# A second PSUM bank for x positions, three clamp and weight buffers, two units of lead, and the sum of the two weighted products on GpSimd

## The edit

Units are prepared two ahead (AHEAD = 2), with a second bank for x positions (it takes the place of the small bank ps_def) and three clamp and weight buffers in place of two. GpSimd adds the two products of each unit, and its memsets of the second pair's fields move into the woven order. A scene has to be ready one unit earlier.

```diff
--- before.py
+++ after.py
@@ -151,7 +151,7 @@
         if units == len(UNITS):
             return False
 
-        scene = BATCHES[UNITS[min(units + 1, len(UNITS) - 1)][0]][0]
+        scene = BATCHES[UNITS[min(units + AHEAD, len(UNITS) - 1)][0]][0]
         return opened.get(("scene",) + SCENES[scene]) == STEPS["scene"]
 
     while units < len(UNITS):
@@ -183,6 +183,7 @@
 
 
 RING = 4
+AHEAD = 2
 FIELD_DMAS = 5
 
 
@@ -250,12 +251,12 @@
         tab = sb("tab", [128, len(SCENES), 2, NC])
 
 
-        early = sb("early", [128, 15 * NMAX + 2 * BCOLS * C])
-        clamp_x = early[:, 0:4 * NMAX].rearrange("p (s k n) -> p s k n", s=2, k=2)
-        weight_y = early[:, 4 * NMAX:8 * NMAX].rearrange("p (s j n) -> p s j n", s=2, j=2)
-        sums = early[:, 8 * NMAX:14 * NMAX].rearrange("p (g n) -> p g n", g=2 * ROUND)
-        samp_t = early[:, 14 * NMAX:15 * NMAX]
-        samp_s = early[0:H, 15 * NMAX:].rearrange("p (i n) -> p i n", i=2)
+        early = sb("early", [128, 19 * NMAX + 2 * BCOLS * C])
+        clamp_x = early[:, 0:6 * NMAX].rearrange("p (s k n) -> p s k n", s=AHEAD + 1, k=2)
+        weight_y = early[:, 6 * NMAX:12 * NMAX].rearrange("p (s j n) -> p s j n", s=AHEAD + 1, j=2)
+        sums = early[:, 12 * NMAX:18 * NMAX].rearrange("p (g n) -> p g n", g=2 * ROUND)
+        samp_t = early[:, 18 * NMAX:19 * NMAX]
+        samp_s = early[0:H, 19 * NMAX:].rearrange("p (i n) -> p i n", i=2)
 
         US = max(6 * ROW + PAIRS * NB * 32 * C + KW * PB * ZP + OFILLS * 4 * PH + NB * ROW,
                  12 * ROW + NG * 2 * PH + 61 * C + IMG)
@@ -306,9 +307,8 @@
         k_x = take(128, CFILLS * RPX).rearrange("p (r n) -> p r n", r=CFILLS)
 
         ring = [ctx.enter_context(nc.psum_tensor(f"ring{i}", [128, 512], F32)) for i in range(RING)]
-        ps_x, ps_y, ps_acc = (ctx.enter_context(nc.psum_tensor(n, [128, 512], F32))
-                              for n in ("ps_x", "ps_y", "ps_acc"))
-        ps_def = ctx.enter_context(nc.psum_tensor("ps_def", [128, 32], F32))
+        *ps_x, ps_y, ps_acc = (ctx.enter_context(nc.psum_tensor(n, [128, 512], F32))
+                               for n in ("ps_x0", "ps_x1", "ps_y", "ps_acc"))
 
         x_in = [sem("x_in0"), sem("x_in1")]
         early_in = sem("early_in")
@@ -463,10 +463,33 @@
             for br in range(NB):
                 nc.gpsimd.memset(field[0][br][64:128, :], 1.0).then_inc(ones_ready, 1)
                 pool.wait_ge(ones_ready, br + 1)
-            pool.wait_ge(map_ready[1], PAIRS)
-            for br in range(NB):
-                nc.gpsimd.memset(field[1][br][64:128, :], 1.0).then_inc(ones_ready, 1)
-                pool.wait_ge(ones_ready, NB + br + 1)
+
+            added = [0]
+
+            def stage(name, th=0, br=0, b=0):
+                if name == "pha" and th == PAIRS - 1:
+                    for _ in range(STEPS[name] - 1):
+                        yield
+                    pool.wait_ge(map_ready[1], PAIRS)
+                    wait(pool, summed, added[0])
+                    for k in range(NB):
+                        nc.gpsimd.memset(field[1][k][64:128, :], 1.0).then_inc(ones_ready, 1)
+                        pool.wait_ge(ones_ready, NB + k + 1)
+                yield
+
+            def unit(s):
+                size = columns(UNITS[s][0])[1]
+                for _ in range(2):
+                    evacuated(pool, fill())
+                group = s // ROUND
+                wait(pool, folded, group - 1)
+                wait(pool, summed, s)
+                added[0] = s + 1
+                nc.gpsimd.tensor_tensor(sums[:, group % 2 * ROUND + s % ROUND, 0:size],
+                                        weight_y[:, s % (AHEAD + 1), 0, 0:size],
+                                        weight_y[:, s % (AHEAD + 1), 1, 0:size], ALU.add).then_inc(summed, 1)
+
+            program(stage, unit=unit)
 
         @block.sync
         def _(sp):
@@ -595,7 +618,7 @@
 
             pe.wait_ge(cleared, 2)
             pe.wait_ge(setup_dve, 1)
-            nc.tensor.matmul(ps_def[:, 0:1], ones[:, :], small[:, 0:1], start=True, stop=True)\
+            nc.tensor.matmul(ps_x[1][:, 0:1], ones[:, :], small[:, 0:1], start=True, stop=True)\
                 .then_inc(setup_sum, 1)
 
             def stage(name, th=0, br=0, b=0):
@@ -786,9 +809,9 @@
                 px = field[th][br][0:ONE_ROW + 1, b * IPX + lo:b * IPX + lo + size]
                 if axis == 0:
                     pe.wait_ge(scene_in[BATCHES[i][0]], 16 * FIELD_DMAS)
-                    wait(pe, clamp_a_ready, s)
-                    wait(pe, clamp_b_ready, s)
-                    nc.tensor.matmul(ps_x[:, 0:size], x_sel[:, tap * 128:(tap + 1) * 128], px,
+                    wait(pe, clamp_a_ready, s - 1)
+                    wait(pe, clamp_b_ready, s - 1)
+                    nc.tensor.matmul(ps_x[s % 2][:, 0:size], x_sel[:, tap * 128:(tap + 1) * 128], px,
                                      start=True, stop=True).then_inc(px_full, 1)
                 else:
                     wait(pe, relu_ready, 2 * s)
@@ -826,24 +849,25 @@
                 if s == 0:
 
                     pe.wait_ge(consts_in, 16 * CONSTS)
-                    place(s, 0)
-                    place(s, 1)
+                    for n in range(AHEAD):
+                        place(n, 0)
+                        place(n, 1)
                 pe.wait_ge(tab_ready, 2 * scene + 2)
-                if s + 1 < len(UNITS):
-                    place(s + 1, 0)
+                if s + AHEAD < len(UNITS):
+                    place(s + AHEAD, 0)
                 for j in range(2):
                     n = fill()
                     bank = free(pe, n)
                     pe.wait_ge(clamp_a_ready, s + 1)
                     nc.tensor.matmul(bank[:, 0:size], tab[:, scene, 0, j * 128:(j + 1) * 128],
-                                     clamp_x[:, s % 2, 0, 0:size], start=True, stop=False)
+                                     clamp_x[:, s % (AHEAD + 1), 0, 0:size], start=True, stop=False)
                     pe.wait_ge(clamp_b_ready, s + 1)
                     nc.tensor.matmul(bank[:, 0:size], tab[:, scene, 1, j * 128:(j + 1) * 128],
-                                     clamp_x[:, s % 2, 1, 0:size], start=False, stop=True)\
+                                     clamp_x[:, s % (AHEAD + 1), 1, 0:size], start=False, stop=True)\
                         .then_inc(ring_full[n % RING], 1)
                     if j == 0:
-                        if s + 1 < len(UNITS):
-                            place(s + 1, 1)
+                        if s + AHEAD < len(UNITS):
+                            place(s + AHEAD, 1)
                         if s and s % ROUND == 0:
                             weighted_sum(s // ROUND - 1)
                 if s == len(UNITS) - 1:
@@ -1037,14 +1061,14 @@
             def steps_of(s):
                 size = columns(UNITS[s][0])[1]
                 act.wait_ge(clamp_a_ready, s + 1)
-                steps = clamp_x[:, s % 2, 1, 0:size]
-                link(nc.scalar.activation(steps, ps_x[:, 0:size], ACT.Relu, bias=y_bias[:, 2:3], scale=-1.0))
+                steps = clamp_x[:, s % (AHEAD + 1), 1, 0:size]
+                link(nc.scalar.activation(steps, ps_x[s % 2][:, 0:size], ACT.Relu, bias=y_bias[:, 2:3], scale=-1.0))
                 nc.scalar.activation(steps, steps, ACT.Relu, bias=ones[:, 0:1], scale=-1.0).then_inc(clamp_b_ready, 1)
 
                 act.wait_ge(py_full, s + 1)
-                wait(act, summed, s - 1)
+                wait(act, summed, s - AHEAD)
                 for j in range(2):
-                    nc.scalar.activation(weight_y[:, s % 2, j, 0:size], ps_y[:, 0:size], ACT.Relu,
+                    nc.scalar.activation(weight_y[:, s % (AHEAD + 1), j, 0:size], ps_y[:, 0:size], ACT.Relu,
                                          bias=y_bias[:, j:j + 1]).then_inc(relu_ready, 1)
 
             def copy_out(i):
@@ -1068,9 +1092,10 @@
                 for _ in range(2):
                     fill()
                 if s == 0:
-                    steps_of(s)
-                if s + 1 < len(UNITS):
-                    steps_of(s + 1)
+                    for n in range(AHEAD):
+                        steps_of(n)
+                if s + AHEAD < len(UNITS):
+                    steps_of(s + AHEAD)
                 if s > TAPS and s % TAPS == CLOSE - 1:
                     copy_out(s // TAPS - 1)
                 if s == len(UNITS) - 1:
@@ -1118,7 +1143,7 @@
                 step(v.tensor_scalar(small[:, 7:8], bnp[:, 2:3], small[:, 4:5], None, ALU.mult))
                 step(v.tensor_tensor(bn_bias[:, :], bnp[:, 1:2], small[:, 7:8], ALU.subtract))
                 dve.wait_ge(setup_sum, 1)
-                step(v.tensor_scalar(bn_scale[:, :], ps_def[:, 0:1], small[:, 4:5],
+                step(v.tensor_scalar(bn_scale[:, :], ps_x[1][:, 0:1], small[:, 4:5],
                                      1.0 / (B * C * C * TAPS) / LEVELS, ALU.mult, ALU.mult))
 
```

(19 more changed lines are left out.)

## The computation

```python
def deform_conv(x, wp, bp, wc):
    offset = conv2d(x, wp, 1) + bp[None, :, None, None]
    xpad = jnp.pad(x, ((0, 0), (0, 0), (1, 1), (1, 1)))
    ...
    p = p0[None] + p_n[None, :, None, None] + offset
    ...
    g_lt = (1 + (qltx - px)) * (1 + (qlty - py))
    g_rb = (1 - (qrbx - px)) * (1 - (qrby - py))
    ...
    xo = g_lt[:, None] * gather(qltx, qlty) + g_rb[:, None] * gather(qrbx, qrby) + g_lb[:, None] * gather(qltx, qrby) + g_rt[:, None] * gather(qrbx, qlty)
    xo = xo.reshape(b, c, h, w, KS, KS).transpose(0, 1, 2, 4, 3, 5).reshape(b, c, h * KS, w * KS)
    return conv2d(xo, wc, 1, stride=KS)

xf = jnp.fft.rfft2(x, axes=(2, 3))
amp, pha = jnp.abs(xf), jnp.angle(xf)
amp3 = deform_conv(amp, wp_a, bp_a, wc_a)
pha3 = deform_conv(pha, wp_p, bp_p, wc_p)
...
xr = jnp.abs(jnp.fft.irfft2(out_c, s=(H, W), axes=(2, 3)))
return conv2d(xr, w0, s0 // 2) + b0[None, :, None, None]
```

## Baseline

| | us |
|---|---|
| median of 3 runs (lowest, highest) | 1526.46 (1523.54, 1529.48) |
| profiled execution: its own time | 1525.51 |
| span of the slowest core, which the profile shows | 1523.7 |
| TensorE busy | 1285.9 (84%) |
| VectorE busy | 910.4 (60%) |
| ScalarE busy | 817.5 (54%) |
| GpSimd busy | 16.5 (1%), 19 instructions |
| the add of a unit on VectorE (L1384), 288 times | 167.8, mean 582 ns |
| TensorE waits at L791 for L1042, by stretch: 200 to 400 us | 37.7 |
| 400 to 600 us | 9.6 |
| 600 to 800 us | 41.8 |
| 800 to 1000 us (longest 11.6) | 32.6 |
| 1000 to 1200 us | 3.2 |
| 1200 to 1400 us (longest 12.3) | 20.8 |
| TensorE busy of 200 us, 400 to 600 and 600 to 800 us | 190.4 and 156.4 |

### Its profile

The page is one execution under the profiler, slowest core; times in us unless marked ns, Lnnn a source line. Parts: engine busy times, 40 slices in busy tenths (PEclk is TensorE's granted clock), DMA queues, the critical chain, the costliest instruction groups (busy, mean ns, idle before and its releaser), DMA issues. The chain is left out here.

```text
span 1523.7 us, 17619 instructions; the slowest of 8 cores (1516.9 to 1523.7 us)
## 1 busy us (share of the span) xinstructions
PE 1285.9 (84%) x5766; PEld 659.0 (43%) x5766; DVE 910.4 (60%) x1580; ACT 817.5 (54%) x1484; POOL 16.5 (1%) x19
## 2 busy tenths in 40 slices
PE   3773997787889999977675989999999599999958
PEld 2741443333445455433332444555444244444434
DVE  6536457777775454677774566556356456565652
ACT  2443664546566566545544565566266356666632
POOL 2000000000001000000000000000000000000000
PEclk9786999999999999999998999999999899999978
DMA  5200000000000000000002000000000200000000
GB/s 134 85 11 7 1 13 9 9 2 8 2 2 3 1 13 3 13 9 8 9 2 62 13 3 2 2 3 2 22 2 2 55 2 2 2 2 4 2 13 22
DMA packets 18051, 21.41 MB, mean 14 GB/s; under 512 B 10110, under 2 KB 15026, under 8 KB 17836
## 3 DMA queue, kind: packets, MB, share of 16 engines
q1 hardware_dynamic: 17964, 20.29, 5.2%
HBM read 10.03 MB, written 8.14 MB: 12 GB/s over the span
## 5 line engine op out<-in xcount | busy, mean ns | idle before, releaser
L1378 DVE SCALAR_TENSOR_TENSOR early<-early,ring 128x392 f32<-128x392 f32 (+1 forms) x576 | 327.0, 575 | 350.9 <-PE ring L841 290.1
L838 PE MATMUL ring<-early,tab 128*128 128x392 f32 (+1 forms) x1152 | 514.9, 529 | 0.0
L841 PE MATMUL ring<-early,tab 128*128 128x392 f32 (+1 forms) x1152 | 498.5, 515 | 0.0
L1041 ACT ACTIVATE early<-ps_x,y_bias 128x392 f32<-128x392 f32 (+1 forms) x288 | 172.5, 599 | 485.8 <-DVE early L1361 483.7
L1047 ACT ACTIVATE early<-ps_y,y_bias 128x392 f32<-128x392 f32 (+1 forms) x576 | 308.4, 585 | 6.1 <-PE ps_y L795 5.9
L841 PEld LDWEIGHTS ring<-early,tab 128*128 128x128 f32 x1152 | 222.7, 193 | 182.5 <-issue 63.5
L838 PEld LDWEIGHTS ring<-early,tab 128*128 128x128 f32 x1152 | 200.1, 194 | 134.4 <-issue 127.8
L791 PE MATMUL ps_x<-field,x_sel_p 82*128 82x392 bf16 (+1 forms) x288 | 98.5, 342 | 175.2 <-ACT early L1042 150.1
L1361 DVE TENSOR_SCALAR early<-ps_x 128x392 f32<-128x392 f32 (+1 forms) x288 | 165.7, 575 | 48.5 <-PE ps_x L791 41.0
L1042 ACT ACTIVATE early<-early,ones 128x392 f32<-128x392 f32 (+1 forms) x288 | 182.3, 633 | 9.4
L1384 DVE TENSOR_TENSOR early<-early 128x392 f32<-128x392 f32 (+1 forms) x288 | 167.8, 582 | 26.5 <-DVE early L1378 0.4
(11 more groups left out here) (165 smaller groups left out, 752.9 us busy)
## 6 DMA issues: line engine op xcount, KB each, us to landing
field<-pieces_s SPq DMA_DIRECT2D x32, 57.1 KB
point_d<-u SPq DMA_DIRECT2D x4, 406.0 KB, 3.1
u<-point_d SPq DMA_DIRECT2D x4, 406.0 KB
u<-samp_d SPq DMA_DIRECT2D x8, 203.0 KB
u<-in_x SPq DMA_DIRECT2D x2, 784.0 KB, 7.9
x_d<-u SPq DMA_DIRECT2D x1, 1568.0 KB, 8.3
u<-x_d SPq DMA_DIRECT2D x4, 392.0 KB, 6.1
out<-u SPq DMA_DIRECT2D x16, 98.0 KB, 2.2
```

Source lines behind the costliest of these rows:

```text
L838: nc.tensor.matmul(bank[:, 0:size], tab[:, scene, 0, j * 128:(j + 1) * 128], clamp_x[:, s % 2, 0, 0:size], start=True, stop=False)
L841: nc.tensor.matmul(bank[:, 0:size], tab[:, scene, 1, j * 128:(j + 1) * 128], clamp_x[:, s % 2, 1, 0:size], start=False, stop=True)\
L1041: link(nc.scalar.activation(steps, ps_x[:, 0:size], ACT.Relu, bias=y_bias[:, 2:3], scale=-1.0))
L1378: v.scalar_tensor_tensor(rows, rows, 1.0, bank[:, 0:size], ALU.min, ALU.mult)\
```

## Measured

Change in run time: -3.2%.

The changed kernel takes 1476.92 us (median; 1476.68 to 1477.12), 48.6 us less than the 1525.55 us of the kernel before beside it: ratio 0.9678, interval 0.9658 to 0.9698. In a later comparison, beside new runs of the kernel before (1520.74 us), it took 1476.74 us, a ratio of 0.9710 (0.9697 to 0.9723). So the change saves 2.9 to 3.2%. Medians are over all executions of a kernel; ratios leave out those in which one half of the chip ran at a lower granted clock and took over 1% longer, so a ratio is not quite the quotient of the medians.

What follows compares the result with a forecast made beforehand. TensorE was taken to bound the units, idling 150.1 us at placing x. 1526 us less 56 of gains plus 30 for later folds gave 1500, set to 1497 for folds with slack; range 1462 to 1530 us.

Steps and rivals of the forecast that it cites:

- Slow pieces keep their pace: Scene stretches: a unit whose piece waits for ScalarE's cast takes 6.5 us, and two units of lead don't cure that.
- The two long waits: TensorE's waits of 11.6 and 12.3 us at placing x: together they give back 5 us.
- 3 us a scene: Seven scene stretches, some 12 us of waits each: the add off VectorE and a little lead give back 21 us.
- Later folds, 30 us: TensorE's folds: GpSimd's 1.1 us add makes about 60 of 96 folds 0.5 us later, a loss of 30 us.
- Short waits: TensorE's other short waits at placing x, 40 us outside scenes and the long waits: 30 us of them go.
- the sum of the gains: 56 us: TensorE's waits at placing x: 21 us from scenes, 5 from the long waits and 30 from short waits.
- The strongest way to a slower time: At the folds: a GpSimd add of 2.3 us delays each of 96, 1633 us at worst; 1.7 us gives 1576; slower 0.15.

## Looking back

### Why the direction was right and the size too small

**The main cause.** The change saves 48.6 us because a second bank for x positions, three buffers and two units of lead let TensorE go on while VectorE and ScalarE are in a slow piece of side work: with these alone, and the add left on VectorE, the kernel took 1476.27 us (ratio 0.9701 to the kernel before, 1521.25 us beside it), the whole time of the kernel that had the add moved too (0.9678 and 0.9710 in two comparisons). TensorE's 150.1 us of waiting at placing x became 100.5 us at placing y and 11.7 us at the fold. The add moved to GpSimd is worth 1.15% without the lead (1503.86 against 1521.25 us), but adds nothing that can be resolved to it.

**Slow pieces keep their pace: held.** The prediction said that where a piece waits for ScalarE's cast, the chain of clamp, ScalarE's steps, ScalarE's cast and VectorE's piece would stay at 6.5 us. From one clamp to the next it measures 6.52 us before, 6.53 with the lead alone and 6.53 after; VectorE only waits longer for the cast, 2.96 us in place of 2.30. That is where most of the hoped-for 150 us stayed: of the 100.5 us, 27.1 lie between 200 and 400 us and 42.9 between 600 and 800 us. The two long waits, 12.3 and 11.6 us before, are still 11.1 and 10.2 us; 2.6 us came back in them where 5 were forecast.

**3 us a scene: right in size by luck.** The seven scenes prepared between units gained 6.5 us (the first three) and 12.2 us (the other four), 2.7 us each on core 1. The prediction gave this to the add of 0.58 us taken off VectorE in pieces that VectorE bounds, and to a little lead. But such a unit took 5.39 us after and 5.29 before, and the lead alone, with the add kept, gained 6.6 and 9.6 us, 2.3 us a scene. With the add on GpSimd cut to 8 columns the same unit took 4.69 us and a scene gained 4.6 us (by the medians of the eight cores the three gains are 3.0, 2.3 and 4.7 us a scene): the relief is real, 0.6 us a unit, and was eaten up by a collision that the prediction did not have. While GpSimd's add of two SBUF operands runs, VectorE's operations with two SBUF inputs wait, and GpSimd's add waits behind VectorE's tensor_scalar. All VectorE and GpSimd instructions of that stretch in the changed kernel:

```profile
625.73 1.06 DVE L1331 TENSOR_SCALAR pieces_s<-place_a,limit 32x1624 bf16<-32x1624 f32 x1
625.83 1.83 POOL L488 TENSOR_TENSOR early<-early 128x392 f32<-128x392 f32 x1 [3.23 <-DVE early L1402]
626.71 2.65 DVE L1332 TENSOR_TENSOR place_a<-place_a,pieces_s 32x1624 f32<-32x1624 f32 x1
```

The add starts 0.1 us into VectorE's tensor_scalar and takes 1.83 us in place of its usual 1.01: it ends 0.87 us after the tensor_scalar, which ended at 626.79. The next VectorE operation then takes 2.65 us in place of 1.83; 0.82 us more, where the add, which ended at 627.66, had 0.95 us still to run. The add that saved VectorE 0.58 us costs it 0.82 us here.

Over the kernel VectorE lost 167.8 us of adds, yet its busy time fell only from 910.4 to 778.9 us, 36.3 us less than those adds. Added up one by one, VectorE's other operations took about 31 us longer, half of it in three lines of the scene pieces (14.7 to 20.5, 14.7 to 19.9 and 8.5 to 13.1 us) and most of the others in trigonometry. With the add cut to 8 columns those three lines are back at 14.7, 14.7 and 8.5 us, and the kernel took 1446.69 us, ratio 0.9533. The Trainium skill, "SBUF — State Buffer", section "Who interferes with whom", says that a VectorE instruction with two SBUF inputs contends with a GpSimd instruction that reads SBUF, that one in a two-port mode contends with GpSimd too, and that in this mode the second to start blocks in full. The trace agrees: of the eight runs of the operation that took 2.65 us (L1332) the first, ahead of the units and so without adds, took 1.83 us, and the mean of all is 2.56 us; VectorE's products, which read one input from PSUM, stayed at 576 ns against 575. How much of the 19 to 24 us that lateness does not explain is this blocking was not isolated; it is what the longer operations suggest.

**Later folds, 30 us: mis-sized.** A fold is TensorE's product over three finished sums. GpSimd's time was well estimated, 1.1 us against 1.01 us undisturbed, 1.15 us in the mean. The Trainium skill, "GPSIMD Engine Reference", section 3.1, has a ratio of 1.96 to VectorE for a longer add; here it is 1.01 to 0.57, 1.8. But a fold was charged 0.5 us in 60 cases. Where TensorE is the bound, in the last 57 units, one fold was seen to start 0.22 us after TensorE was ready, and moving each fold one unit later gained 3.6 us there (201.1 to 197.5 us), 0.19 us for each of 19 folds. In the whole kernel the later folds gained 6.5 us (1476.74 to 1470.21). The error is the add's whole excess counted as wait: TensorE had other work in the gap. That a later sum costs little where TensorE waits for VectorE anyway fits the small remainder of 2.9 us, but was not tested.

**Short waits and the sum of the gains: 56 us, right only on balance.** Off, amp, pha and back pieces gained 16.5 us and the last 57 units 5.2 us; with the 6.5 us of the later folds added back it is about 28 us, where 30 were forecast for short waits. All gains together, 48.6 and 6.5 us, are 55 us where 56 were forecast. This is a balance of two misses: with the add cut to 8 columns the gain was 71 us by the ratio and 75 us by the medians, 15 to 19 us more than forecast, and what the whole add takes while it runs, 19 to 24 us, had no term at all. As these two cancel, the fold term, 30 against 6.5 us, is what is left of the 20 us by which the forecast of 1497 us was too slow.

**The strongest way to a slower time did not come.** It needed an add of 1.7 to 2.3 us on GpSimd. Undisturbed the add took 1.01 us; it reached 1.83 us only behind a VectorE operation.

**What the prediction did not see in the lead.** It is cut short at the one bank for y positions: y of unit s + 2 was placed in the middle of unit s, where it waits for the relu of unit s + 1. With y placed half a unit later the kernel took 1463.77 us, ratio 0.9620. The wait there fell from 100.5 to 47.6 us, but 43 us more appeared at the fold, so how early y is placed and how early the fold stands have to be chosen together. The later y and the later fold in one kernel were not tried. Nor was a smaller step from the kernel before: its wait at placing x was for ScalarE's second step (L1042), which reads no PSUM. The bank was last read by the first step (L1041), 0.6 us earlier, and what a signal there would have gained is open.

### What to carry to other kernels

A wait at the first instruction that needs a slow neighbour is not worth its sum: with more lead 150 us became 100 us at the next bank in line, because stretches in which another engine's chain is the pace stay as they are. Measure the period of such a stretch, and forecast what one more unit of lead absorbs once in it. Before an elementwise operation goes to idle GpSimd, list what VectorE will run at that moment: operations with a PSUM input kept their length here, those with both inputs in SBUF and a one-input f32 one were drawn out by what was left of GpSimd's instruction. And charge a later result only with the part that the consumer's engine can't fill with other work. A sum that comes out right may hold two misses that cancel: an experiment that takes one term away shows it.

### What the runs showed of the hardware that was not expected

GpSimd's add of 128x392 f32 took 1.01 us alone and 1.83 us when started behind a VectorE tensor_scalar on SBUF. An add of only 8 columns took 0.20 us alone and 1.02 us behind such a tensor_scalar (1.06 us long): it ended 0.07 us after it. VectorE's 32x1624 operations went from 1.83 to 2.65 us and from 1.84 to 2.54 us for two SBUF inputs, and from 1.06 to 1.70 us for one (L1329), when they started while an add was running. The lines of VectorE and GpSimd for the last of these:

```profile
620.67 1.06 DVE L1328 TENSOR_SCALAR place_a<-place_a,limit 32x1624 f32<-32x1624 f32 x1
620.77 1.82 POOL L488 TENSOR_TENSOR early<-early 128x392 f32<-128x392 f32 x1 [2.82 <-DVE early L1402]
621.77 1.70 DVE L1329 TENSOR_SCALAR pieces_s<-place_a,limit 32x1624 f32<-32x1624 f32 x1
```

In these three cases the adds had 0.95, 0.83 and 0.82 us still to run and the operations took 0.82, 0.70 and 0.64 us longer, so each was held for nearly the rest of the add, although they cover 32 partitions and the add 128. Products and clamps, which read PSUM, did not stretch beside an add: the product that started at 1379.32 us, inside an add, took 0.56 us.
